# Cross-attention and mixture-of-experts kernel: the second norm's transposed rows come from transposing DMAs on half words, and the second norm stands directly behind the first

## The diff under test

The TensorE transposes of x2 (rows_T) go. SyncE issues a transposing DMA from x2w into a new tile x2Tw (two buffers), and two copies join its halves into x2T: ScalarE the high half words, GpSimd the low ones. The users of x2T stand one iteration later. VectorE's second_norm stands directly behind norm_in in the loop; it stood behind three groups of add_bias_and_max.

```diff
+            def turn_rows(b, s):
+                wait(sp, x2T_done, b - 1)
+                wait(sp, x2T_low_done, b - 1)
+                sp.dma_start_transpose(x2Tw[s % 2][:, :, :], x2w[s % 2][:, :]).then_inc(x2t_done[s % 2], 16)
...
                 if live(b - 2):
                     store_rows(b - 2, s - 2)
-                if live(b - 3):
-                    store_rows_T(b - 3, s - 3)
-                if s % 4 == 3 and live(b - 4):
-                    store_logits(b - 4)
+                    turn_rows(b - 2, s - 2)
+                if live(b - 4):
+                    store_rows_T(b - 4, s - 4)
+                if s % 4 == 0 and live(b - 5):
+                    store_logits(b - 5)
...
+            def rows_low(b, s):
+                pool.wait_ge(x2t_done[s % 2], 16 * rounds(b, s, 2))
...
+                pool.tensor_copy(x2T[s % 4][:, :, :].bitcast(u16).rearrange("p c (t h) -> p h c t", h=2)[:, 0, :, :],
+                                 x2Tw[s % 2][:, 0:DC, :]).then_inc(x2T_low_done, 1)
...
                     if live(b - 2):
                         split_words(b - 2, s - 2)
+                    if live(b - 3):
+                        rows_low(b - 3, s - 3)
...
-            def rows_T(b, s):
-                pe.wait_ge(x2_done, b + 1)
-
-                pe.wait_ge(qT_done, b + 5 if below(b, B - 4) else B)
-                if not below(b, B - 4):
-                    pe.wait_ge(x2T_done, b)
-                for c in range(DC):
-                    last = pe.transpose(front[:, DC + c, :], x2[s % 2][:, c * P:(c + 1) * P], ident[:, :])
-                last.then_inc(x2t_done, 1)
...
-                act.activation(x2T[s % 4][:, :, :], front[:, DC:2 * DC, :], ACT.Copy).then_inc(x2T_done, 1)
+                words = x2T[s % 4][:, :, :].bitcast(u16).rearrange("p c (t h) -> p h c t", h=2)
+                act.activation(words[:, 1, :, :], x2Tw[s % 2][:, DC:2 * DC, :], ACT.Copy).then_inc(x2T_done, 1)
...
-                if s % 4 == 2 and live(b - 3) and below(b, B):
-                    logits(b - 3)
+                if s % 4 == 3 and live(b - 4):
+                    logits(b - 4)
...
             def second_norm(b, s):
                 dve.wait_ge(rstd2, b + 1)
-                wait(dve, x2t_done, b - 1)
                 wait(dve, x2w_done, b - 1)
...
                 if live(b + 3):
                     norm_in(b + 3, s + 3)
+                if live(b - 2):
+                    second_norm(b - 2, s - 2)
                 if live(b + 1):
                     add_bias_and_max(b + 1, s + 1, 0)
                     add_bias_and_max(b + 1, s + 1, 3)
                     add_bias_and_max(b + 1, s + 1, 1)
-                if live(b - 2):
-                    second_norm(b - 2, s - 2)
```

More of the change, by code:

```diff
@@ L119, in attention_phase @@
         x2w = [sb(f"x2w{s}", [P, 2 * D], u16) for s in range(2)]
+        x2Tw = [sb(f"x2Tw{s}", [P, 2 * DC, P], u16) for s in range(2)]
         x2T, lg = sh.x2T, sh.lg
@@ L192, in attention_phase @@
         x2w_done = sem("x2w_done")
-        x2t_done = sem("x2t_done")
+        x2t_done = [sem(f"x2t_done{s}") for s in range(2)]
         x2T_done = sem("x2T_done")
+        x2T_low_done = sem("x2T_low_done")
         lgp_done = sem("lgp_done")
@@ L241, in store_rows @@
                 sp.dma_start(xn_d[b], x2w[s % 2][:, :]).then_inc(x2_st[s % 2], 16)
+            def turn_rows(b, s):
+                wait(sp, x2T_done, b - 1)
+                wait(sp, x2T_low_done, b - 1)
+                sp.dma_start_transpose(x2Tw[s % 2][:, :, :], x2w[s % 2][:, :]).then_inc(x2t_done[s % 2], 16)
             def store_rows_T(b, s):
                 sp.wait_ge(x2T_done, b + 1)
+                sp.wait_ge(x2T_low_done, b + 1)
                 sp.dma_start(xT_d[:, b], x2T[s % 4][:, :, :]).then_inc(x2T_st[s % 4], 16)
@@ L285, in body @@
                     store_rows(b - 2, s - 2)
-                if live(b - 3):
-                    store_rows_T(b - 3, s - 3)
-                if s % 4 == 3 and live(b - 4):
-                    store_logits(b - 4)
+                    turn_rows(b - 2, s - 2)
[3 more added lines that the diff above has]
+                    store_logits(b - 5)
             batches(body)
+            store_rows_T(B - 1, 3)
             store_logits(B - 1)
@@ L344, in ctx_lo @@
                                    ALU.subtract).then_inc(clo_done, 1)
+            def rows_low(b, s):
+                pool.wait_ge(x2t_done[s % 2], 16 * rounds(b, s, 2))
+                if s % 4 == 0:
+                    wait(pool, lgp_done, b // 4)
+                if at_least(b, 4):
+                    pool.wait_ge(x2T_st[s % 4], 16 * (rounds(b, s, 4) - 1))
+                pool.tensor_copy(x2T[s % 4][:, :, :].bitcast(u16).rearrange("p c (t h) -> p h c t", h=2)[:, 0, :, :],
+                                 x2Tw[s % 2][:, 0:DC, :]).then_inc(x2T_low_done, 1)
             def residual(b, s):
@@ L355, in split_words @@
                 wait(pool, x2_st[s % 2], 16 * (rounds(b, s, 2) - 1))
+                wait(pool, x2t_done[s % 2], 16 * (rounds(b, s, 2) - 1))
                 pool.tensor_copy(x2w[s % 2][:, :].rearrange("p (h d) -> p h d", h=2),
@@ L401, in transposes @@
                 wait(pe, qT_done, b)
-                wait(pe, x2T_done, b - 4)
                 for c in range(DC):
@@ L457, in probs_T @@
                     wait(pe, pT_done[g + 2], b)
-                    if g == 0 and s % 4 == 2 and at_least(b, 6):
-                        pe.wait_ge(lg_done, (b - 2) // 4)
+                    if g == 0 and s % 4 == 3 and 7 <= b < B - 1:
+                        pe.wait_ge(lg_done, (b - 3) // 4)
                 elif g == 2:
@@ L512, in logits @@
                 pe.wait_ge(x2T_done, b + 1)
-                if below(b, B - 3):
-                    pe.wait_ge(pT_done[2], b + 3)
+                pe.wait_ge(x2T_low_done, b + 1)
+                if below(b, B - 5):
+                    pe.wait_ge(pT_done[2], b + 4)
                 else:
@@ L550, in body @@
                     project_k(b + 3, s + 3)
-                if live(b - 2) and below(b, B + 1):
-                    rows_T(b - 2, s - 2)
                 if live(b):
@@ L576, in last_batches @@
                 weigh_values(b, s)
-                rows_T(b - 1, s - 1)
                 steps.up(0, 0, 1, 3, None)
@@ L581, in last_batches @@
                 steps.up(1, 1, 1, 1, None)
-                rows_T(b, s)
                 steps.up(1, 1, 1, 2, None)
+                steps.up(1, 1, 1, 3, None)
                 logits(b)
-                steps.up(1, 1, 1, 3, None)
                 pe.wait_ge(lg_done, B // 4)
@@ L618, in rows @@
             def rows(b, s):
-                act.wait_ge(x2t_done, b + 1)
+                act.wait_ge(x2t_done[s % 2], 16 * rounds(b, s, 2))
                 if s % 4 == 0:
-                    wait(act, lgp_done, b // 4 if isinstance(b, int) else (b - s % 4) // 4)
+                    wait(act, lgp_done, b // 4)
                 if at_least(b, 4):
                     act.wait_ge(x2T_st[s % 4], 16 * (rounds(b, s, 4) - 1))
-                act.activation(x2T[s % 4][:, :, :], front[:, DC:2 * DC, :], ACT.Copy).then_inc(x2T_done, 1)
+                words = x2T[s % 4][:, :, :].bitcast(u16).rearrange("p c (t h) -> p h c t", h=2)
+                act.activation(words[:, 1, :, :], x2Tw[s % 2][:, DC:2 * DC, :], ACT.Copy).then_inc(x2T_done, 1)
             def exps(b, s, g):
@@ L672, in body @@
                     negate_bias(2 * b + 5)
-                if s % 4 == 2 and live(b - 3):
-                    logits_out(b - 3)
+                if s % 4 == 3 and live(b - 4):
+                    logits_out(b - 4)
                 if live(b - 1):
@@ L687, in body @@
                     values(b + 1, s + 1)
-                if live(b - 2):
-                    rows(b - 2, s - 2)
+                if live(b - 3):
+                    rows(b - 3, s - 3)
                 if live(b):
@@ L711, in last_batches @@
                 outputs(b, s)
-                rows(b - 1, s - 1)
+                rows(b - 2, s - 2)
                 steps.hidden_hi(0, 0, 2)
@@ L718, in last_batches @@
                 steps.hidden(1, 1)
-                rows(b, s)
+                rows(b - 1, s - 1)
                 steps.hidden_hi(1, 1, 1)
@@ L722, in last_batches @@
                 steps.hidden(1, 2)
-                logits_out(b)
                 steps.hidden_hi(1, 1, 2)
+                rows(b, s)
                 steps.hidden(1, 3)
                 steps.hidden_hi(1, 1, 3)
+                logits_out(b)
             act.wait_ge(v1_made, 5)
```

## The program it belongs to

```python
# x, ctx: (128, 128, 256) float32, 16 heads of 16
x = x + xattn(layernorm(x), ctx, ctx, Wq, bq, Wk, bk, Wv, bv, rel_emb)   # softmax(q k^T / 4 + bias) v
h = layernorm(x)                       # the second norm
logits = einsum('bsd,ed->bse', h, gate_w)
w, idx = top_k(softmax(logits).transpose(0, 2, 1), 16)                   # 16 rows of each of 16 experts
routed = scatter_add(expert_ffn(h[idx]) * w)                             # Wg, Wu, Wd, gelu
x = x + routed + (gelu(h @ Ws_g.T) * (h @ Ws_u.T)) @ Ws_d.T
```

## Baseline

| what | value |
|---|---|
| median of 3 runs | 2576.63 us |
| the profiled execution, its own time | 2576.77 us |
| its span, granted clock | 2575.0 us, 0.997 |
| 400 to 600 us (attention), busy: TensorE, VectorE, ScalarE, GpSimd | 198.59, 193.12, 188.57, 168.03 us |
| second norm (L760), 400 to 800 us | 54 times in 400 us, mean 809 ns |
| first norm (L753), same form | 54 times, mean 413 ns |
| TensorE transposes of x2 (L438) | 110 in 400 us, weight loads of 139 ns |
| ScalarE copy to x2T (L624) | 55 times, mean 385 ns, 19.1 us idle before them |
| GpSimd split into half words (L356), 128x512 u16 | mean 609 ns |
| GpSimd keep_residual (L323), 128x256 f32 | mean 732 ns |
| GpSimd ctx_lo (L343), 128x512 f32 | mean 1280 ns |
| transposing DMA of 128x1024 half words (FFN phase) | median 4.4 us from issue to landing |

### Profiler output for the unedited kernel

How to read it: one execution, slowest core, us unless ns; L and a number is a source line. 1 busy time by engine, 2 the same in 40 slices (tenths; PEclk the granted TensorE clock), 3 DMA queues, 4 the chain that set the end, 5 groups by cost and what they waited for, 6 DMA issues and landing times.

```text
span 2575.0 us, 59982 instructions
## 1 busy us (share of the span) xinstructions
PE 2538.4 (99%) x19988; PEld 2185.1 (85%) x19988; DVE 1952.7 (76%) x6955; ACT 1565.8 (61%) x3467; POOL 1516.0 (59%) x1689
## 2 busy tenths in 40 slices
PE   8999999999999999999999999999999999999997
PEld 7888888888888888888888888888888888888886
DVE  8999999999999986785555566666666666666664
ACT  7899999999999994433333344444444444444443
POOL 6888888888888870000000136666666666666664
PEclk9999999999999999999999999999999999999999
DMA  4233333333333324233332356666666666666654
GB/s 130 86 97 92 92 98 94 92 92 94 93 95 92 99 80 144 99 99 99 99 99 90 97 126 119 121 120 115 118 118 117 121 121 120 122 121 123 121 97 53
DMA packets 330529, 270.67 MB, mean 105 GB/s; under 512 B 154096, under 2 KB 300912, under 8 KB 330096
## 3 DMA queue, kind: packets, MB, share of 16 engines
q1 hardware_dynamic: 279968, 198.91, 28.3%
q0 software_dynamic: 49152, 67.14, 15.7%
q10 hardware_dynamic: 1104, 0.79, 0.1%
HBM read 130.44 MB, written 102.76 MB: 91 GB/s over the span
## 4 chain that ended last, share of the span: by engine, by line
PE 87%; DVE 8%; issue 3%; ACT 1%; POOL 0%; DMA 0%; SPq 0%; DVEq 0%; ACTq 0%
PE bank L1156 39%; PE quad L1176 13%; PE quad L473 8%; PE quad L1180 7%; PE bank L449 4%; PE quad L495 4%; PE quad L413 4%; PE quad L484 3%; PE quad L427 3%; DVE sc L796 3%; PE quad L507 2%; PE quad L404 1%; PE quad L438 1%; DVE kT L776 1%; PE quad L523 1%
## 5 line engine op out<-in xcount | busy, mean ns | idle before, releaser
L1156 PE MATMUL bank<-xhi,whi 128*128 128x512 f32 x1536 | 600.1, 391 | 1.6 <-DVE nbias L1443 1.6
L1156 PE MATMUL bank<-xlo,whi 128*128 128x512 f32 x1536 | 598.4, 390 | 0.0
L1156 PE MATMUL bank<-xhi,wlo 128*128 128x512 f32 x1536 | 598.4, 390 | 0.0
L1114 POOL DMA_INDIRECT out<-yo,idx x256 | 416.2, 1626 | 253.0 <-DVE yo L1470 182.6
L1093 POOL DMA_INDIRECT inp<-normed_rows,idx x256 | 294.0, 1148 | 401.9 <-DVE xlo L1418 307.5
L1176 PE MATMUL quad<-wd_parts,hhi 128*128 128x512 f32 x1536 | 528.3, 398 | 0.0
L1266 ACT ACTIVATE nbias<-bank 128x512 f32<-128x512 f32 x384 | 228.6, 595 | 396.7 <-PE bank L1156 396.7
L1272 ACT ACTIVATE hhi<-nbias 128x512 fp32r<-128x512 f32 x384 | 243.0, 633 | 371.2 <-DVE nbias L1443 371.1
L1450 DVE TENSOR_TENSOR hlo<-nbias,hhi 128x512 fp32r<-128x512 f32 x384 | 266.0, 693 | 266.9 <-ACT hhi L1272 266.9
L796 DVE CUSTOM_DVE_ANT_0 sc<-bank,nbias 128x128 f32<-128x128 f32 x2048 | 451.6, 286 | 4.5 <-PE bank L449 3.4
L1180 PE MATMUL quad<-wd_parts,hlo 128*128 128x256 f32 x1536 | 369.3, 282 | 0.0
(11 more groups left out here) (114 smaller groups left out, 4148.2 us busy)
## 6 DMA issues: line engine op xcount, KB each, us to landing
xt<-in_x SPq DMA_DIRECT2D x128, 128.0 KB, 2.5
ct<-in_ctx SPq DMA_DIRECT2D x64, 256.0 KB, 3.3
x_rows<-x SPq DMA_DIRECT2D x128, 128.0 KB, 3.0
normed_rows<-x2w SPq DMA_DIRECT2D x128, 128.0 KB, 1.7
normed_rows_transposed<-x2T SPq DMA_DIRECT2D x128, 128.0 KB, 1.9
inp<-normed_rows_transposed SPq DMA_DIRECT2D x32, 512.0 KB, 5.7
res<-x_rows SPq DMA_DIRECT2D x32, 512.0 KB, 5.0
out<-yo SPq DMA_DIRECT2D x32, 512.0 KB, 3.3
```

The source lines that it names most:

```text
L1114: pool.indirect_dma_start(out=out_rows, in_=yo[q % 2][:, r, :], in_offset=None, out_offset=bass.IndirectOffsetOnAxis(ap=idx_e[es][:, q * R ...
L1156: last = pe.matmul(bank[:, :], w[k][ws][:, c * F + f * P:c * F + (f + 1) * P], x[s][:, c, :], start=m == 0, stop=m == len(parts) - 1)
```

## Timing with the edit

The edit cost 5.2% of the run time.

The changed kernel takes 2709.74 us (median of 4 runs, 2708.84 to 2711.44) against 2576.6 us: a ratio of 1.0517, 95% interval 1.0499 to 1.0536, so 133 us slower.

What follows compares the result with a forecast made beforehand. VectorE, busy 193 of 200 us, was taken to bound the attention; the second norm's 1.0 us more in each of 125 iterations summed to 2702 us. Forecast 2690 us, 2614 to 2718 us in 8 cases of 10; 0.90 slower.

Steps and rivals of the forecast that it cites:

- The hold-up: Second norm in its new place: GpSimd's next large instruction delays it until 0.14 us after that ends; without this, 2615 us.
- The wait for the root: VectorE between first and second norm: stands still about 0.7 us per iteration until GpSimd delivers the second norm's inverse root.
- Both terms together: Second norm in the attention loop: standing still plus delay by GpSimd cost 1.0 us more in each of 125 iterations, 2702 us.
- what leaves TensorE and what comes to ScalarE and GpSimd: Attention loop: removed transposes, ScalarE's copy and GpSimd's added copy (0.35 us) lie beside VectorE's path; TensorE's saving buys nothing.
- The last batches change little: End of the attention: the last batches keep their order on VectorE and change little; no size given.
- The way to the other side: Second norm neither waits nor is delayed as engines realign; VectorE gains 0.4 us an iteration, 2527 us; chance of faster 0.07.

## Looking back

### Why the prediction was right, and where its sizes were off

The kernel lost 133 us because VectorE, the full engine of the attention loop, now takes up the second norm 0.70 us before its inverse root exists, and then runs it beside a GpSimd instruction that holds it up. With the order alone changed and TensorE's transposes kept, the kernel took 2701.2 us, 124.7 us more than before. The hold-up is worth 85 us of the 133, the wait an estimated 38 us (0.70 + 0.41 - 0.81 us, 125 times), and the handover to the FFN 7.7 us.

- The wait for the root was forecast at about 0.7 us in each of 125 iterations. The trace shows 33.6 us of idle time before 48 norms, 0.70 us each, released by GpSimd's inverse root. The cause is the order of the program: the statistics of x1 are the last piece of VectorE's iteration, the norm is the second piece of the next one, and one first norm of 0.41 us is all that lies between, while GpSimd needs 1.01 us from the end of the statistics (503.60) to the root (504.61).
- The hold-up was forecast to last until 0.14 us after GpSimd's next instruction ends, from a case before the change where a norm had stood beside another GpSimd instruction. Beside the instruction of 1.27 us the norm took 1.35 us and ended 0.15 us after it; beside the residual sum it took 0.83 us; the mean was 1087 ns. With GpSimd made to wait until the norm was done, the norm took 0.41 us and the kernel 2624.9 us, 84.8 us less than with the whole change. The Trainium skill, SBUF — State Buffer, "SBUF: two separate sides", says that VectorE in some modes and GpSimd share a pair of ports as an exclusive lock, held for a whole instruction by whichever starts first; the trace agrees, with GpSimd starting 0.07 us ahead of the norm and the norm ending 0.15 us after it.
- Both terms together were forecast at 1.0 us an iteration and came to 0.70 + 1.09 - 0.81 = 0.98 us; the first norms of the two traces spread by the same 0.98 us. That sum gave 2702 us, and the measured time lies 7.7 us above it, as much as the handover grew. The likeliest time was put at 2690 us, 12 us under the sum and without a reason given; the hold-up was complete in this trace, so nothing spoke for going lower. Those 12 us are the larger part of the 20 us by which the forecast was low.
- That what leaves TensorE and what comes to ScalarE and GpSimd changes little was right for the loop: with the transposing DMAs and the second norm in its old place the kernel took 2586.8 us. GpSimd's copy was sized at 0.35 us and took 0.47 us; ScalarE's went from 0.385 to 0.49 us; neither engine was the limit.
- "The last batches change little" was too small. The span grew by 7.7 us behind the last first norm, and the DMA turn with the norm in its old place cost 10.2 us, 5.1 us of it (1638.3 against 1633.2 us) behind the last first norm. In the last batches there is no later iteration in which to hide the longer path: TensorE waited 2.22 us for the rows and 0.91 us for the logits. The DMA was only a part of it. Its rows had landed by 1117.80 us, and ScalarE began its copy at 1119.94 because it stood behind another instruction in ScalarE's order. TensorE also lost its clock for a moment, as the last section shows. No run separates these parts.
- The way to the other side, an alignment in which the norm neither waits nor is held up, doesn't come by itself, since VectorE's own order feeds the root. Its size was too large: with another root put in that was ready, and the wait gone, the norm took 407 ns and the kernel 2544.7 us, 31.9 us less than before, where the forecast, from 0.4 us an iteration, was 2527 us, 50 us less. The loop gained 37.4 us, 0.29 us an iteration, since TensorE came close behind (VectorE waited 4.1 us in 400 us for the queries), and the handover took 4.5 us more than before.

### What to carry to other kernels

When an instruction of the full engine is moved, look at where its operand comes from before looking at what it runs beside: if the full engine itself starts the chain that makes the operand (here the statistics, then two small GpSimd instructions), the distance between the two places in its own order has to cover the answer, here 1.0 us. Then look at what the answering engine starts next, because a shared resource can turn a wait into a wait and a hold-up; a cheap wait on the engine that has time (0.53 us of GpSimd here) gave back 85 us of the 133, though the kernel stayed 48 us slower than before. Work that moved off an engine that wasn't the limit gained nothing in the loop here (4.4 us longer with the second norm in its old place), and its longer path cost another 5 us where nothing was left to hide it.

### What the runs showed of the hardware that was not expected

TensorE's clock fell at the handover. Windows of the changed kernel (us; busy us and instructions of PE, PEld, DVE, ACT, POOL; granted clock; DMA share, GB/s):

```profile
1118.00:1120.00 2.00, 0.24 (x2) 0.00 (x0) 1.37 (x2) 0.60 (x2) 1.09 (x1) 1.00 0.00 0
1120.00:1122.00 2.00, 1.08 (x16) 0.59 (x16) 1.39 (x2) 1.24 (x4) 0.00 (x0) 0.62 0.19 66
1122.00:1124.00 2.00, 1.55 (x5) 1.35 (x6) 0.69 (x1) 0.40 (x2) 0.00 (x0) 0.50 0.15 41
1124.00:1126.00 2.00, 2.00 (x8) 1.71 (x8) 0.00 (x0) 0.00 (x0) 0.00 (x0) 0.50 0.49 98
1126.00:1128.00 2.00, 2.00 (x10) 1.72 (x9) 0.00 (x0) 0.00 (x0) 0.00 (x0) 0.67 0.96 365
1128.00:1130.00 2.00, 2.00 (x13) 1.74 (x12) 0.00 (x0) 0.00 (x0) 0.00 (x0) 1.00 0.98 374
```

After the 2.2 us in which it waited for the last transposed rows, TensorE's granted clock went to 0.50, the level of 1.2 GHz, and came back to 1.00, 2.4 GHz, by 1128; from the start of one 128x512 product to the next, with a 128x256 one between, it took 0.64 us at the low level and 0.35 us at the high one. The kernel before kept 1.00 over the same work:

```profile
992.00:994.00 2.00, 2.00 (x12) 1.70 (x12) 1.35 (x2) 0.99 (x2) 0.00 (x0) 1.00 0.45 86
```

It does 12 instructions in 2 us there, the changed kernel 8. The fall came with the turn by DMA and its waits: in the kernel with the order alone changed every 2 us stretch from 1106 to 1122 us, its handover, was granted 1.00, while the kernel with the turn alone had 0.50 from 1000 to 1004 us. An estimate from these rows: 18 products lie between 1122.45 and 1127.78 us, about 0.3 us each against 0.175 at the high level, and the 16 small ones took 1.08 us against 0.65 before, so the clock cost 2 to 3 us and the waits 3.1 us. How the handover's extra time divides between them was not separated by a run.
